# Filling TensorE's pauses with products of the identity matrix: an align, experts and attention kernel on one core

## The chip, the core and the metric

One NeuronCore of a Trainium2 chip runs the whole program. TensorE multiplies matrices (stationary operand loaded first, then the moving operand streamed; results in PSUM, eight banks), VectorE, ScalarE and GpSimd (POOL in the profile) work elementwise, and SyncE (SP) issues most DMAs. Each engine works through its own queue in program order; semaphores tie them together. The metric is the time on the device in microseconds, the median of several executions.

## The reference, cut to what matters

There are 8 batches of 100 tokens with 512 features, and a context of 722 rows per batch. Four layers follow each other, all in float32.

```python
# layer 1: align the context to the tokens
D = sqrt(max(aa + bb - 2 * ctx @ ln(x).T, 0))        # distances, 722 x 100
R = dtw_cost(D); path = backtrack(R)                 # dynamic time warping
x = x + zeros(100, 512).at[j_idx].add(ctx[i_idx])    # path products
# layer 2: 16 experts, the best 3 per token
gate = top3(softmax(ln(x) @ gate)); gate /= sum(gate)
x = x + sum_e gate_e * (relu(ln(x) @ W1[e] + b1[e]) @ W2[e] + b2[e])
# layer 3: attention of the tokens over the kept context rows and the tokens, 8 heads
x = x + softmax(mask(rms(q) @ rms(k).T / 8)) @ v @ W_out + b_out
# layer 4: feed-forward with four low-rank experts, the best 2 per token
x = x + sum_e w_e * (relu(ln(x) @ Wi.T + lora_e(ln(x))) @ Wo.T)
```

## The kernel before

The program is a chain of blocks, and a barrier of all five engines stands between two blocks (the lines of `allocator`, L48 and L49, and the line of the block itself). Inside a block each engine has its own list of instructions, written out by hand; the order on TensorE is the order of the Python calls.

`distances` (L78): VectorE normalizes the tokens, TensorE turns them (`turn`, L312), then multiplies each batch's context with them (`products`, L324) and sums squared context rows with a column of ones (`lengths`, L335). TensorE's order is: turns of batches 0 to 3, products of batch 0, turns of batches 4 to 7, lengths of batch 0, two small products, the tokens' own lengths (`pbb`, L351), and then products and lengths of batches 1 to 7. VectorE can finish no distance before it has copied `pbb` (L258). The distances go to HBM and come back in the layout of `warp`.

`warp` (L368): VectorE walks through the DTW recurrence and then through the backtrack; TensorE helps with differences of the costs and meanwhile makes the attention's keys and values.

`route` (L891): the path goes to HBM and back, TensorE multiplies it with the context rows (`along_path`, L1014, bank `px`), turns the normalized tokens (L1022), and computes the gate's logits (L1030). VectorE then finds each token's three experts and its slot in a table sorted by expert. POOL and VectorE build one-hot tables, and TensorE inverts them into slot -> token and slot -> gate with 24 products into `ptab` (L1049). POOL gathers the first three tiles of tokens with them, and the block ends.

`experts` (L1165): per tile of 128 slots TensorE turns the tokens (`ptx`, L1240), multiplies with W1 (`phid`, L1257) and W2 (`py`, L1265).

`attend_full` is skipped unless a batch keeps more than 128 context rows. `attend` (L1338): VectorE normalizes the tokens, TensorE turns them (L1452), makes value rows (L1462), queries and keys (L1475), head means (`mean_of`, L1484, bank `sum_b`), and then goes through the heads. `feed_forward` ends the program.

`res["ident"]` is a 128 x 128 float32 identity that POOL writes at the start (L182, L185).

Of the kernel before, what the change touches and what calls it, by code (L numbers as in the profile page):

```python
# [13 lines left out]
B, S, D = 8, 100, 512  # L14
C = 722
P = 128
# [26 lines left out]
def allocator(nc, ctx):  # L43
    used = []

    def clear():

        nc.clear_and_free_semaphores(used)  # L48
        nc.all_engine_barrier()  # L49
    ctx.callback(clear)  # L50

    def sb(name, shape, dt=FP32):
        return ctx.enter_context(nc.sbuf_tensor(name, shape, dt))

    def pb(name, shape):

        n = 1
        for m in shape[1:]:
            n *= m
        bank = ctx.enter_context(nc.psum_tensor(name, [P, 512], FP32))[0:shape[0], 0:n]  # L60
        return bank if len(shape) == 2 else bank.rearrange("p (a b) -> p a b", b=shape[2])

    def sem(name):
        used.append(nc.alloc_semaphore(name))
        return used[-1]
    return sb, pb, sem


def make_linker(eng, sem):

    def link(ins):
        sem[1] += 1
        ins.then_inc(sem[0], 1)
        eng.wait_ge(sem[0], sem[1])
    return link


def distances(nc, io, res):  # L78

    ctx = ExitStack()  # L80
    with ctx:
        sb, pb, sem = allocator(nc, ctx)
        x_sb, ident = res["x"], res["ident"]
# [17 lines left out]
        pbb = [pb(f"pbb{i}", [P, 512]) for i in range(2)]  # L101
# [201 lines left out]
        @block.tensor  # L303
        def _(pe):
            pe.wait_ge(id1, 1)
            pe.wait_ge(on, 1)
            def turn(b):
                pe.wait_ge(xl_ok, b + 1)
                if b >= 2:
                    pe.wait_ge(xt_ok, b - 1)  # L310
                for k in range(KD):
                    ins = pe.transpose(tp[b % 2][:, k, 0:S], xl[:, b, k * P:(k + 1) * P], ident[0:S, 0:S])  # L312
                ins.then_inc(tp_ok, 1)

            def products(b):
                pe.wait_ge(ct_in[b % NCT], 16 * (b // NCT + 1))
                if b < 2:
                    pe.wait_ge(xt_ok, (1, B)[b])
                for t in range(CT):
                    r, q = TR[t], t % TPT  # L320
                    if q == 0 and b >= 2:
                        pe.wait_ge(d2_ok, 2 * b + t // TPT - 3)
                    for k in range(KD):
                        ins = pe.matmul(pd[b % 2][t // TPT][0:r, q * S:(q + 1) * S], cT[b % NCT][:, k, TO[t]:TO[t] + r],  # L324
                                        xlT[:, k, b * S:(b + 1) * S], start=k == 0, stop=k == KD - 1)
                    if q == TPT - 1:
                        ins.then_inc(pd_ok, 1)

            def lengths(b):

                pe.wait_ge(cs_ok, b + 1)
                if b >= 2:
                    pe.wait_ge(aa_ok, b - 1)
                for t in range(CT):
                    ins = pe.matmul(pa[b % 2][0:TR[t], t:t + 1], cs[b % 2][:, TO[t]:TO[t] + TR[t]], ones[:, 0:1], start=True, stop=True)  # L335
                ins.then_inc(aa_mm, 1)

            for b in range(B // 2):
                turn(b)
            products(0)  # L340
            for b in range(B // 2, B):
                turn(b)
            lengths(0)
            pe.wait_ge(tri_ok, 2)
            pe.wait_ge(kept_ok, 1)
            pe.matmul(prk[:, :], lower[:, :], kept[:, :, :].rearrange("p t b -> p (t b)"), start=True, stop=True).then_inc(rk_ok, 1)
            pe.matmul(ptk[:, :], onesb[:, :], kept[:, :, :].rearrange("p t b -> p (t b)"), start=True, stop=True).then_inc(rk_ok, 1)
            for g in range(2):
                if g == 0:
                    pe.wait_ge(lens_ok, 1)  # L350
                pe.matmul(pbb[g][:, 0:400], ones[0:S, :], lens[:, 4 * g:4 * g + 4, :].rearrange("p b s -> p (b s)"),  # L351
                          start=True, stop=True).then_inc(bb_mm, 1)
            for n in range(1, B):
                if n >= AHEAD:
                    lengths(n)
                products(n)
                if n < AHEAD:
                    lengths(n)
# [532 lines left out]
def route(nc, io, res):  # L891

    ctx = ExitStack()
    with ctx:
        sb, pb, sem = allocator(nc, ctx)
        x_sb, ctx_rows, ident, ones = res["x"], res["ctx_rows"], res["ident"], res["ones"]
# [33 lines left out]
        ptab = pb("ptab", [P, 3 * NT])  # L930
        over_ok, tile_ok, of_ok, in_ok, tab_mm, idx_ok, kept_rows = (sem(n) for n in (
            "over_ok", "tile_ok", "of_ok", "in_ok", "tab_mm", "idx_ok", "kept_rows"))
        px = [pb(f"px{i}", [S, D]) for i in range(2)]
        pt = [pb(f"pt{i}", [P, KD, P]) for i in range(2)]
        pl = pb("pl", [S, B, E_N])
        prank = pb("prank", [S, B * E_N])
# [2 lines left out]
        pathf_ok, px_ok, x_ok, var_ok, st_ok, xn_ok = (sem(n) for n in ("pathf_ok", "px_ok", "x_ok", "var_c", "st_c", "xn_ok"))  # L939
# [4 lines left out]
        p_out = [sem(f"p_out{b}") for b in range(B)]  # L944
# [59 lines left out]
        @block.tensor  # L1004
        def _(pe):
            def along_path(b):

                pe.wait_ge(res["rows_in"][b], 32)
                pe.wait_ge(pathf_ok, b + 1)
                if b >= 2:  # L1010
                    pe.wait_ge(x_ok, b - 1)
                for t in range(CT):
                    r = CR[t]
                    ins = pe.matmul(px[b % 2][:, :], pathf[0:r, b % NPF * CT + t, :], ctx_rows[0:r, b * CT + t, :], start=t == 0, stop=t == CT - 1)  # L1014
                ins.then_inc(px_ok, 1)

            def turn(b):
                pe.wait_ge(xn_ok, b + 1)
                if b >= 2:
                    pe.wait_ge(xnT_ok, b - 1)  # L1020
                for k in range(KD):
                    ins = pe.transpose(pt[b % 2][:, k, 0:S], xn[:, b, k * P:(k + 1) * P], ident[0:S, 0:S])  # L1022
                ins.then_inc(pt_ok, 1)

            def logits(b):
                if b == 0:
                    pe.wait_ge(gate_in, 16)
                pe.wait_ge(xnT_ok, b + 1)
                for k in range(KD):
                    ins = pe.matmul(pl[:, b, :], xnT[b % 2][:, k, :], gate_w[:, k, :], start=k == 0, stop=k == KD - 1)  # L1030
                ins.then_inc(pl_ok, 1)


            for n in range(B + 2):
                if n < B:
                    along_path(n)
                if 1 <= n <= B:
                    turn(n - 1)
                if n >= 2:
                    logits(n - 2)  # L1040
            pe.wait_ge(hot_ok, 1)
            pe.wait_ge(cs_ok, 2)
            pe.matmul(prank[:, :], before[:, :], chosen[:, :, :].rearrange("p b e -> p (b e)"), start=True, stop=True).then_inc(rank_ok, 1)
            pe.matmul(ptot[:, :, :].rearrange("p b e -> p (b e)"), ones[0:S, 0:S], chosen[:, :, :].rearrange("p b e -> p (b e)"), start=True, stop=True).then_inc(rank_ok, 1)
            pe.wait_ge(of_ok, 2)
            for i in range(KB):
                if i % B == 0:
                    pe.wait_ge(in_ok, i // B + 1)
                ins = pe.matmul(ptab[:, :], in_tile[:, i, :], of_tile[:, i, :, :].rearrange("p c t -> p (c t)"), start=i == 0, stop=i == KB - 1)  # L1049
            ins.then_inc(tab_mm, 1)  # L1050

        @block.scalar
        def _(act):
# [284 lines left out]
def attend(nc, io, res):  # L1338

    ctx = ExitStack()  # L1340
    with ctx:
        sb, pb, sem = allocator(nc, ctx)
        x_sb, ident, lat, att = res["x"], res["ident"], res["lat"], res["att"]
# [27 lines left out]
        bank = [pb(f"ba{i}", [P, D]) for i in range(8)]  # L1371
        turn_b, val_b, qk_b, sum_b = bank[0:2], bank[2:4], bank[4:7], bank[7]
# [73 lines left out]
        def _(pe):  # L1446
            def turn(b):
                pe.wait_ge(lat_ok, b + 1)
                if b >= 2:
                    pe.wait_ge(ln_ok, b - 1)  # L1450
                for k in range(KD):
                    ins = pe.transpose(turn_b[b % 2][:, k * P:k * P + S], lat[:, b, k * P:(k + 1) * P], ident[0:S, 0:S])  # L1452
                ins.then_inc(t_mm, 1)
# [116 lines left out]
            def spread_weights(k):  # L1570
# [5 lines left out]
                    pe.wait_ge(lt_ok, 1)  # L1576
                pe.matmul(bank[1 - k][:, 0:NH2], res["ones"][0:S, :], res["wdiag"][k].rearrange("p b s -> p (b s)"), start=True, stop=True).then_inc(wb_mm, 1)

            turn(0)
            turn(1)  # L1580
            value_rows(0)
# [17 lines left out]
            for p in range(PAIRS + PB):  # L1599
                b, r = p // PB - 1, p % PB  # L1600
# [932 lines left out]
```

## Time and profile before

| | us |
|---|---|
| median of 3 runs | 1213.69 (1210.82 to 1214.38) |
| profiled execution, its own time | 1209.31 |
| its span | 1207.6 |
| TensorE (PE) busy in it | 1046.7 |
| VectorE (DVE) busy | 460.6 |
| mean granted TensorE clock | 0.937 of full |

The profile shows one execution. "PE" is the matmuls, "PEld" the weight loads, which overlap them. A float32 product appears as two records, a transpose as one. The granted clock has two levels, 1.00 (2.4 GHz) and 0.50 (1.2 GHz). In rows in order of time, the bracket at the end gives the idle time of the engine ahead of the row and what ended it.

### The profile page before, as it was taken

How to read it: one execution, taken by the hardware profiler on the slowest of the kernel's cores; microseconds unless marked ns; L12 is line 12 of the kernel's file. 1: busy time of each engine (PE TensorE's matmuls, PEld its weight loads, DVE VectorE, ACT ScalarE, POOL GpSimd, SP SyncE). 2: the span in 40 equal slices, each digit the busy share in tenths (PEclk: the TensorE clock that was granted, in tenths of full speed). 3: DMA queues.
4: the chain of work that ended last, by engine and by line, in shares of the span. 5: the costliest groups of instructions: out<-in, count | busy, mean ns of one | idle time of the engine just before them, and what ended most of it. 6: DMA issues, size and time to landing. Idle time of an engine off the chain costs nothing. (4 is left out here: it accounts for less than half of the span.)

```text
span 1207.6 us, 16936 instructions
## 1 busy us (share of the span) xinstructions
PE 1046.7 (87%) x5202; PEld 673.3 (56%) x5203; DVE 460.6 (38%) x1698; ACT 336.9 (28%) x802; POOL 225.3 (19%) x341
## 2 busy tenths in 40 slices
PE   6967679946926999999999999929999999999997
PEld 5963235522426777677767667615446665555554
DVE  6848888883570000000000000036765463121212
ACT  4424756770001222222222222214245431000000
POOL 0863021110021121112111111110030001111211
PEclk9888799967956999999999999969999999999999
DMA  8877005128405475766586555560011005000000
GB/s 302 226 163 225 1 1 182 54 98 217 155 14 174 131 252 188 272 195 231 182 297 216 182 182 182 174 190 16 1 69 72 1 1 157 1 1 0 14 14 28
DMA packets 71761, 152.81 MB, mean 127 GB/s; under 512 B 12026, under 2 KB 16258, under 8 KB 70870
## 3 DMA queue, kind: packets, MB, share of 16 engines
q1 hardware_dynamic: 63454, 131.21, 32.0%
q0 software_dynamic: 6928, 17.04, 6.3%
q10 hardware_dynamic: 1320, 3.84, 1.1%
q8 instruction: 28, 0.46, 0.2%
q14 instruction: 31, 0.25, 0.1%
HBM read 131.83 MB, written 20.25 MB: 126 GB/s over the span
## 5 line engine op out<-in xcount | busy, mean ns | idle before, releaser
L1288 ACT ACTIVATE att<-phid,b 128x128 f32<-128x128 f32 x216 | 79.4, 368 | 307.8 <-PE phid L1257 307.8
L1310 DVE TENSOR_TENSOR att<-py,att 128x512 f32<-128x512 f32 x27 | 18.7, 692 | 369.1 <-PE py L1265 369.1
L1257 PEld LDWEIGHTS phid<-tiles,shared 128*128 128x128 f32 x896 | 111.5, 192 | 37.4 <-issue 37.4
L1257 PEld LDWEIGHTS phid<-tiles,Wmem 128*128 128x128 f32 x832 | 105.4, 195 | 38.9 <-issue 38.9
L1257 PE MATMUL phid<-tiles,shared 128*128 x896 | 114.4, 276 | 1.1 <-issue 0.2
L1257 PE MATMUL phid<-tiles,Wmem 128*128 x832 | 108.2, 279 | 5.5 <-issue 4.5
L1265 PE MATMUL py<-shared,att 128*128 128x512 f32 x224 | 110.0, 593 | 0.0
L1265 PE MATMUL py<-Wmem,att 128*128 128x512 f32 x208 | 102.2, 593 | 0.0
L2347 PE MATMUL acc<-tiles 128*128 128x400 f32 x256 | 90.6, 505 | 0.0
L2413 DVE SCALAR_TENSOR_TENSOR tiles<-bf,shared 128x400 f32<-128x400 f32 x64 | 32.4, 568 | 129.9 <-PE bf L2332 129.6
L2306 PE MATMUL bf<-shared,Wmem 128*128 128x400 f32 x192 | 70.0, 501 | 2.0 <-PEq L49 1.3
L1332 POOL DMA_INDIRECT sum_d<-att,to_row x27 | 43.1, 1595 | 144.4 <-DVE att L1313 144.4
L2347 PEld LDWEIGHTS acc<-tiles 128*128 128x128 f32 x256 | 47.1, 190 | 40.4 <-issue 8.6
L1014 PE MATMUL px<-ctx_rows,cost_mem 128*100 128x512 f32 (+1 forms) x96 | 44.2, 613 | 20.9 <-DVE cost_mem L1072 20.9
L2256 POOL TENSOR_TENSOR tiles<-tiles 128x400 f32<-128x400 f32 x32 | 32.4, 1033 | 153.4 <-DVE tiles L2413 153.4
L2306 PEld LDWEIGHTS bf<-shared,Wmem 128*128 128x128 f32 x192 | 36.1, 190 | 29.9 <-issue 2.0
L877 DVE TENSOR_TENSOR_SCAN cost_mem<-reach_mem,cost_mem,enter 128x93 bf16<-128x93 bf16 x115 | 47.3, 411 | 11.8
L1752 DVE RECIPROCAL shared<-shared 128x400 f32<-128x400 f32 x16 | 42.4, 2652 | 20.9 <-ACT shared L1659 20.7
L2273 ACT COPY outT<-acc 128x400 f32<-128x400 f32 x4 | 1.8, 494 | 172.4 <-PE acc L2347 172.4
L1475 PE MATMUL ba<-shared,Wmem 128*128 128x400 f32 x128 | 46.1, 504 | 2.6 <-DVE qT L1755 1.6
L203 POOL TENSOR_SCALAR Wmem<-slots_row,pos_k 128x128 bf16<-128x128 f32 x48 | 39.5, 843 | 22.5 <-DVE pos_k L137 22.5
L1265 PEld LDWEIGHTS py<-shared,att 128*128 128x128 f32 x224 | 36.1, 192 | 13.4 <-issue 13.4
(382 smaller groups left out, 1638.9 us busy)
## 6 DMA issues: line engine op xcount, KB each, us to landing
Wmem<-in_W SPq DMA_DIRECT2D x16, 2048.0 KB, 14.1
shared<-in_W SPq DMA_DIRECT2D x16, 2048.0 KB, 12.1
cT<-in_ctxT SPq DMA_DIRECT2D x8, 1444.0 KB, 9.4
ctx_rows<-in_ctx SPq DMA_DIRECT2D x8, 1280.0 KB
Wmem<-in_Wkv SPq DMA_DIRECT2D x2, 2048.0 KB, 9.1
att<-in_b SPq DMA_DIRECT2D x16, 256.0 KB, 14.3
tiles<-in_WoT SPq DMA_DIRECT2D x4, 1024.0 KB, 14.6
Wmem<-in_WiT SPq DMA_DIRECT2D x3, 1024.0 KB, 7.1
```

Source lines behind the costliest of these rows:

```text
L203: pool.tensor_scalar(sel[:, b, t, :], slots_row[:, :], pos[:, t, b:b + 1], None, ALU.is_equal)
L877: dve.tensor_tensor_scan(walk[:, q, 1:NO], code[:, q, :], enter[:, :], walk[:, q, 0:1], ALU.mult, ALU.max).then_inc(scanned_r, 1)
L1014: ins = pe.matmul(px[b % 2][:, :], pathf[0:r, b % NPF * CT + t, :], ctx_rows[0:r, b * CT + t, :], start=t == 0, stop=t == CT - 1)
L1257: ins = pe.matmul(ph[j % NH][:, :], W1[u][:, k, j * P:(j + 1) * P], xgT[:, bass.ds(w, 1), k * P:(k + 1) * P].rearrange("p o t -> p (o t)") ...
L1265: ins = pe.matmul(py[:, :], hT[:, j - 2, :], W2[u][:, j - 2, :], start=j == 2, stop=j == HJ + 1)
L1288: act.activation(hT[:, j, :], ph[j % NH][:, :], ACT.Relu, bias=b1[:, bass.ds((e + u) * HJ + j, 1)]).then_inc(relu_ok, 1)
L1332: pool.indirect_dma_start(out=res["sum_d"], out_offset=bass.IndirectOffsetOnAxis(ap=to_row[:, 0:1], axis=0), in_=y[:, :], in_offset=None, ...
L1475: ins = pe.matmul(qk_b[j % 3][:, 0:NH2], w, lnT[:, k, g * NH2:(g + 1) * NH2], start=k == 0, stop=k == KD - 1)
L1752: link(dve.reciprocal(inv[j % 2][:, :], inv[j % 2][:, :]))
L2256: pool.tensor_tensor(hs[i % 4][:, :], h1[i % 4][:, :], h2[i % 2][:, :], ALU.add).then_inc(hs_ok, 1)
L2306: pe.matmul(bank[i % NBK][:, 0:NT4], Wi[k][:, f * P:(f + 1) * P], xT[:, k, g * NT4:(g + 1) * NT4], start=k == 0, stop=False)
L2347: ins = pe.matmul(acc[k][:, 0:NT4], WoT[:, f, k * P:(k + 1) * P], hs[i % 4][:, :], start=f == 0, stop=f == FJ - 1)
```

## The change

A helper issues `n` products of a square matrix with itself into a bank. It is called at seven places with the identity: in `distances` three times into `pbb[0]`, in `route` three times into a `px` bank, in `attend` once into `sum_b`. Each of these banks is started afresh by the next real product into it. In `route` three waits are put ahead of them: for the first path block in HBM (`p_out[0]`), and, ahead of the 36, for all updates of x (`x_ok`) and for VectorE's slot comparison (`over_ok`). The `px` banks are declared with 128 partitions instead of 100, and the old name is a slice of them.

```diff
+def keep_awake(pe, bank, square, n):
+
+    for i in range(n):
+        pe.matmul(bank[:, 0:P], square[:, :], square[:, :], start=True, stop=True)
@@ distances, tensor
+            keep_awake(pe, pbb[0], ident, 18)
             for b in range(B // 2):
+                if b == 2:
+                    keep_awake(pe, pbb[0], ident, 8)
                 turn(b)
+            keep_awake(pe, pbb[0], ident, 10)
             products(0)
@@ route
-        px = [pb(f"px{i}", [S, D]) for i in range(2)]
+        px_whole = [pb(f"px{i}", [P, D]) for i in range(2)]
+        px = [whole[0:S, :] for whole in px_whole]
@@ route, tensor
+            pe.wait_ge(p_out[0], 16)
+            keep_awake(pe, px_whole[1], ident, 18)
             for n in range(B + 2):
                 if n < B:
                     along_path(n)
@@
             pe.matmul(ptot[:, :, :].rearrange("p b e -> p (b e)"), ones[0:S, 0:S], chosen[:, :, :].rearrange("p b e -> p (b e)"), start=True, stop=True).then_inc(rank_ok, 1)
+            pe.wait_ge(x_ok, B)
+            pe.wait_ge(over_ok, 1)
+            keep_awake(pe, px_whole[0], ident, 36)
             pe.wait_ge(of_ok, 2)
             for i in range(KB):
                 if i % B == 0:
                     pe.wait_ge(in_ok, i // B + 1)
                 ins = pe.matmul(ptab[:, :], in_tile[:, i, :], of_tile[:, i, :, :].rearrange("p c t -> p (c t)"), start=i == 0, stop=i == KB - 1)
             ins.then_inc(tab_mm, 1)
+            keep_awake(pe, px_whole[0], ident, 40)
@@ attend, tensor
+            keep_awake(pe, sum_b, ident, 18)
             turn(0)
             turn(1)
             value_rows(0)
```

TensorE's order at the start of the distances, before (`tpa` holds turned tokens, `pd` the products of batch 0; each row gives a line, what it writes and reads, its shape and how many there are in a row):

```order
L2503 ISA
L303 UNCONDITIONAL_BRANCH
L312 MATMUL tpa<-ident,Wmem 128x100 x16
L324 MATMUL pd<-xlT,cT 121x100 x8
L324 MATMUL pd<-xlT,cT 120x100 x16
```

And now:

```order
L2521 ISA
L309 UNCONDITIONAL_BRANCH
L81 MATMUL pbb<-ident 128x128 x18
L318 MATMUL tpa<-ident,Wmem 128x100 x8
L81 MATMUL pbb<-ident 128x128 x8
L318 MATMUL tpa<-ident,Wmem 128x100 x8
L81 MATMUL pbb<-ident 128x128 x10
L330 MATMUL pd<-xlT,cT 121x100 x8
L330 MATMUL pd<-xlT,cT 120x100 x16
```

The four turns stand in two pairs now, with the identity's products ahead of each pair and behind the second. TensorE's order around the slot table's products and the barrier (the branches), before:

```order
L1043 MATMUL prank<-chosen,before 100x128
L1044 MATMUL ptot<-chosen,ones 100x128
L1049 MATMUL ptab<-ctx_rows,reach_mem 128x102 x24
L894 UNCONDITIONAL_BRANCH
L1236 UNCONDITIONAL_BRANCH
L1240 MATMUL ptx<-ident,xg_sb 128x128 x8
```

And now:

```order
L1056 MATMUL prank<-chosen,before 100x128
L1057 MATMUL ptot<-chosen,ones 100x128
L81 MATMUL px<-ident 128x128 x36
L1065 MATMUL ptab<-ctx_rows,reach_mem 128x102 x24
L81 MATMUL px<-ident 128x128 x40
L904 UNCONDITIONAL_BRANCH
L1253 UNCONDITIONAL_BRANCH
L1257 MATMUL ptx<-ident,xg_sb 128x128 x8
```

36 products stand ahead of the table's, and 40 between the table's last and the barrier that all engines wait for.

## Rows read from the trace of the kernel before

**Rows 1.** Page, part 2: TensorE's busy tenths in 40 slices of the span.

```profile
PE   6967679946926999999999999929999999999997
```

**Rows 2.** Stretches: from:to, length, busy us (records) by engine, clock, DMA share, GB/s.

```profile
14.40:20.00 5.60, 5.53 (x27) 5.53 (x28) 5.15 (x13) 2.71 (x2) 0.00 (x0) 1.00 1.03 404
...
76.50:81.50 5.00, 0.00 (x0) 0.00 (x0) 1.25 (x4) 0.71 (x1) 0.00 (x0) 1.00 0.64 134
...
86.20:91.70 5.50, 5.45 (x83) 5.45 (x84) 4.11 (x28) 2.33 (x18) 3.55 (x13) 0.50 1.05 349
91.80:92.50 0.70, 0.66 (x15) 0.48 (x12) 0.56 (x5) 0.40 (x4) 0.00 (x0) 1.00 1.08 266
...
283.30:286.30 3.00, 2.98 (x4) 1.25 (x5) 0.54 (x2) 0.00 (x0) 0.00 (x0) 0.50 0.68 136
...
334.20:334.80 0.60, 0.00 (x1) 0.01 (x1) 0.60 (x2) 0.60 (x1) 0.00 (x0) 0.50 0.00 0
...
359.50:370.10 10.60, 10.55 (x48) 10.32 (x48) 1.08 (x1) 0.00 (x0) 0.00 (x0) 0.50 0.00 0
378.30:385.30 7.00, 5.94 (x27) 5.58 (x27) 1.42 (x2) 1.83 (x5) 0.00 (x0) 0.50 0.73 233
...
805.60:811.90 6.30, 5.26 (x13) 2.73 (x14) 5.80 (x17) 2.81 (x9) 0.00 (x0) 0.50 0.93 304
```

**Rows 3.** TensorE in order of time: start us, us, what, records [idle <-releaser].

```profile
7.87 1.57 PE L312 MATMUL tpa<-ident,Wmem 100*128 100x100 f32 x8 [7.87 <-DVE Wmem L218]
10.94 1.60 PE L312 MATMUL tpa<-ident,Wmem 100*128 100x100 f32 x8 [1.50 <-ACT xlT L280]
14.47 7.97 PE L324 MATMUL pd<-xlT,cT 128*121 128x100 f32 x48 [1.94 <-DMA cT<-in_ctxT]
22.27 0.85 PE L312 MATMUL tpa<-ident,Wmem 100*128 100x100 f32 x8
...
26.92 5.20 PE L324 MATMUL tpa<-xlT,cT 128*121 128x100 f32 x48
...
768.66 2.84 PE L1257 MATMUL phid<-tiles,shared 128*128 x24
771.34 1.02 PE L1265 MATMUL py<-shared,att 128*128 128x512 f32 x2
```

**Rows 4.** POOL's identity, and VectorE's copy of the tokens' lengths, in order of time.

```profile
2.16 0.29 POOL L185 TENSOR_SCALAR_AFFINE_SELECT ident<-ident 128x128 f32<-128x128 f32 x1
...
26.45 1.25 DVE L258 COPY bb<-pbb 128x400 f32<-128x400 f32 x2 [4.89 <-PE pbb L351]
```

**Rows 5.** Path block's issue, path products; wait at the barrier ahead (us, times, longest).

```profile
278.41 0.39 SPq L955 DMA_DIRECT2D reach_mem<-path  x1
...
283.32 12.02 PE L1014 MATMUL px<-ctx_rows,cost_mem 128*100 128x512 f32 x24 [20.93 <-DVE cost_mem L1072]
...
DVE one_e L1065 <- PEq L49: 1.8, 1, 1.8
```

**Rows 6.** POOL's first slot table and TensorE's slot table, in order of time.

```profile
352.74 1.55 POOL L991 TENSOR_TENSOR ctx_rows<-ctx_rows 100x816 f32<-100x816 f32 x1 [76.50 <-DVE ctx_rows L1146]
...
359.55 10.57 PE L1049 MATMUL ptab<-ctx_rows,reach_mem 100*128 100x102 f32 x48 [14.55 <-POOL ctx_rows L995]
```

**Rows 7.** TensorE at the first expert, in order of time.

```profile
378.38 1.94 PE L1240 MATMUL ptx<-ident,xg_sb 128*128 128x128 f32 x8 [8.25 <-PEq L49]
381.30 4.85 PE L1257 MATMUL phid<-tiles,Wmem 128*128 x24 [0.98 <-ACT att L1281]
```

**Rows 8.** VectorE's and TensorE's first work in the attention, in order of time.

```profile
801.49 1.29 DVE L884 BATCH_NORM_STATS2 stats_l<-x_res 100x6 f32<-100x512 f32 x2 [5.33 <-PEq L49]
...
805.64 1.59 PE L1452 MATMUL ba<-ident,tiles 100*128 100x100 f32 x8 [22.36 <-DVE tiles L1747]
808.23 5.51 PE L1462 MATMUL ba<-Wmem,shared 128*100 128x512 f32 x8 [1.00 <-ACT shared L1637]
...
814.26 3.60 PE L1462 MATMUL ba<-Wmem,shared 128*100 128x512 f32 x8
```

## The prediction, made before the changed kernel ran

> **What bounds the kernel now.** I read the page's slices first, then the waits of each engine, then TensorE's own order of time, and last the granted clock of the stretches behind each pause. From the 14th of 40 slices (392 us) to the end TensorE is busy in nine tenths and more of nearly every slice, so there its speed alone counts [rows 1]. Ahead of that it pauses: for the layer norm and the first transfer, for the two DTW passes (VectorE), for the path, for the slot tables, for the gathers, and once more ahead of the attention. Behind each of these pauses it works at half speed (1.2 GHz): the clock column stands at 0.50 at four of the five places of the change [rows 2]. At the fifth, 14.4 us, it reads 1.00, but the records show the half: 27 of the first 48 took 5.6 us and the other 21 the 2.4 that were left, and 48 take 5.20 later [rows 2, 3]. TensorE is busy at half speed for 5.5, 3.0, 10.6, 5.9 and 5.3 us at these places [rows 2], 30.3 us together. At full speed that is 15.1 us less: the ceiling of this change, 1.25% of the span. The Trainium skill, "TensorE: Matmul & The Clock Gate", Part 1 (The HAM clock gate), puts the ramp below 1% of a typical kernel's span, which would be a ceiling of 12 us here; the trace shows a little more, since this kernel pauses so often.
>
> **What the change adds.** 148 products of the identity with itself: 18, 8 and 10 in the distances, 18 ahead of the path products, 36 ahead of the slot table's products, 40 behind them, 18 ahead of the attention. Nothing reads their banks, nothing is removed, and no other engine's order moves. The three waits added are for things done before the next real product can start. What can cost is TensorE's queue: a real product stands behind the fill.
>
> **Price of one.** At full speed the expert's products of this size (128 columns loaded, 128 moving, float32, two records each) go 24 records from 768.66 to 771.34: 0.112 a record, 0.225 us a product [rows 3]. At half speed the nearest row is the slot table: 24 products in 10.57 us, 0.44 us each [rows 6].
>
> **How long is a fill slow.** The trace has no such fill, so the bounds come from dense work behind a pause: half speed lasted 3.0 us from 283.3, 5.6 us from 14.4, 7.0 from 378.3 and 6.3 from 805.6, the last two with a hole of 1 us in them [rows 2]. The fill has no hole, so I take 4.0 us, nearest to the 3.0; the ends are 3.0 and 6.8. Then 18 products take 9.1 x 0.44 = 4.0 us and 8.9 x 0.225 = 2.0 us, together 6.0 us (5.5 to 7.4); 36 take 10.1 us (9.6 to 11.4).
>
> **Distances.** The identity is there at 2.45 us [rows 4]. 18 products end at 8.5 us, where the first turns stood at 7.87 (0.6 late); eight turns at full speed, 0.85 us as at 22.27 instead of 1.57, to 9.4 [rows 3]; 8 products, 1.8 us, to 11.2, where ScalarE's copy let the next turns go at 10.94 (0.3 late) [rows 3]; turns to 12.1; 10 products, 2.25 us, to 14.4, and the DMA lets the first products go at 14.47. These then take 5.2 us, as the series at 26.92, instead of 7.97: 2.7 us [rows 3]. Is it hidden? VectorE sat idle for 4.89 us until the sums that stand behind these products on TensorE [rows 4], so it moves ahead with them, and its results go on to the cost transfer and the DTW. The profiled run was slow there for 5.6 us; a run that is slow for 3.0 gains 1.5. I take 2.3 (late fill: 1.4; best 2.7).
>
> **Path products.** The fill may start at 278.4, when the first path block has landed and SP issues the next [rows 5]; 6.0 us end at 284.4, 1.1 late against 283.32. Two series took 12.02 us; two at full speed, at twice the 3.0 us that were slow, are 1.5 shorter. Net 0.4 here, 1.7 in a run that is slow for 5.6 us, and with a fill of 7.4 us a loss of 0.9. In the slice behind them (302 to 332 us) TensorE is at nine tenths [rows 1], so it counts in full. I take 0.9.
>
> **Slot table.** The 36 products are let go by the comparison that also lets POOL go at 352.74, and POOL's last table lets the real ones go at 359.55 [rows 6]. 352.6 + 10.1 = 362.7, 3.2 late. At full speed 48 records x 0.112 = 5.4 us instead of 10.57: end 368.1 instead of 370.12, so 2.0 us (3.0 us slow: 2.5; 6.8 us: 0.7).
>
> **First expert.** Behind the table POOL gathers, and the stage's barrier lets TensorE go at 378.38, 8.26 us after the table's end [rows 6, 7]. 40 products take 9.0 us, so TensorE now comes last to the barrier. The barrier itself takes under 1.8 us (VectorE's wait at the one before, where ScalarE came last) [rows 5]; I take 1.0. Start 10.0 us behind the table: a loss of 1.7. If the clock holds, the turns and copies ahead of the first expert product are about 0.6 shorter and its 24 records take 2.84 instead of 4.85 us [rows 3, 7]: 2.6 back, net 0.9. Whether it holds across the barrier and the 1 us hole behind the turns, rows of both kinds bear on: it stood for 5.0 us of idleness from 76.5, and was down at 334.2, when TensorE had been idle for 1.4 us behind small products [rows 2]. If it falls, the term is -1.7. I take 0.6, nearer to holding, since the fill is dense up to the barrier.
>
> **Attention.** The fill starts with the block at 801.5 and ends at 807.5, 1.9 late against 805.64. Turn and copy then let the value rows go at 809.6 instead of 808.23; they take 3.6 instead of 5.51 us [rows 8]; end 813.1 against 813.6: 0.5 us (1.0 to -0.6).
>
> **Sum.** 2.3 + 0.9 + 2.0 + 0.6 + 0.5 = 6.3 us. The profiled execution took 1209.31 us for a span of 1207.6 (1.7 around it) and would take 1203.0; it is 4.4 below the median of the three timed runs, 1213.69, from which I count: 1207.4 us. The best ends of all terms give 2.7 + 1.7 + 2.5 + 0.9 + 1.0 = 8.8: 1204.9.
>
> **Rivals.**
> 1. The fills end late. If each start takes the 6.8 us of the long rows and the clock falls over the expert's barrier, the terms are 1.4, -0.9, 0.7, -1.8, -0.6: together -1.2, 1214.9 us; between this and the forecast lies a gain of 1 to 3.5. For it: two of the four rows are over 6 us, and at all places but the last two fills of the distances the fill outlasts its pause even in my reckoning. Against: these two rows have holes, the fill has none. It can't be told from no change.
> 2. Slower: products of the identity don't lift the clock. One operand in every cell's work is zero nearly everywhere, and so it is with the slot table (ones and zeros times few values), which stayed at 0.50 for all its 10.6 us, longer than any other dense stretch [rows 2]. Then each fill runs at 0.44: in the distances 2.5 + 7.9 + 1.6 + 3.5 + 1.6 + 4.4 = 21.5 against 14.5, 7.0 late; path 278.4 + 7.9, 3.0 late; table 352.6 + 15.8, 8.9 late; 40 x 0.44 + 1.0 against 8.26, 10.3 late; attention 801.5 + 7.9, 3.8 late. Together +33, 1247 us. It decides once the fills stay slow for more than about 7 us. Against: products with one-hot operands (86.2 to 91.7, a hundred narrow ones) were followed by 1.00 [rows 2], and the slot table moves 102 columns over 100 rows, fewer than the expert's products. The Trainium skill, "TensorE: Matmul & The Clock Gate", Part 4 (PE-mode transpose), says that transpose-mode work doesn't bring the full clock; the trace agrees as far as the turns from 378.38 ran at 0.50, but the fill is issued as plain products. By that rule carried over to the identity the time would be this rival's.
>
> **Chances.** Forecast (a gain of 3.7 to 9) 0.66; a larger gain, because timed runs pay more for slow starts than the profiled one, 0.04; rival 1, 0.24; rival 2, 0.06. A measurement of this kernel tells 0.3%, 3.6 us, from no change: faster 0.70, same 0.24, slower 0.06. The range 1203.4 to 1213.0 takes in the best ends with 1.5 us of scatter, and most of rival 1.
>
> **What will show it.** Right: records of identity products from 2.5 us, the clock up before 14.5, 283, 359 and 378 us, px series of 5.2 us from the first, the table's 48 records in 5.4 us, the barrier ahead of the experts ended by TensorE. Single steps wrong: a fill still running at 15 or 286 us; the table at 10 us again; the first expert's 24 records at 4.8 us; VectorE's wait of 4.89 us no shorter, or its gain eaten by a transfer ahead of 76 us. The whole is wrong if the identity records keep 0.22 us each.

## The result, and the profile after

The changed kernel takes 1209.34 us (median of 9 runs, 1207.20 to 1210.96) against 1213.69 for the kernel before (9 runs, 1210.82 to 1217.00): 4.35 us less, a ratio of 0.9963 with a 95% interval of 0.9950 to 0.9976. Timed again beside the last experiments it stood at 0.9968 (0.9955 to 0.9981). The forecast was 1207.4 us, a gain of 6.3; the range 1203.4 to 1213.0 holds the time.

The two profiled executions hide this: the changed kernel's took 1209.34 us, span 1207.7, its own median; that of before took 1209.31, span 1207.6, 4.4 under its median and under every one of the 84 timed runs of this kernel (1210.82 was the fastest). Places can be compared in them, ends can't.

TensorE in order of time, changed kernel (start us, us, line, operation, out<-in, shapes, records [idle before <-releaser]):

```profile
2.49 6.52 PE L81 MATMUL pbb<-ident 128*128 128x128 f32 x36 [2.49 <-POOL ident L191]
8.85 0.85 PE L318 MATMUL tpa<-ident,Wmem 100*128 100x100 f32 x8
9.54 1.97 PE L81 MATMUL pbb<-ident 128*128 128x128 f32 x16
...
12.04 2.42 PE L81 MATMUL pbb<-ident 128*128 128x128 f32 x20
14.98 5.29 PE L330 MATMUL pd<-xlT,cT 128*121 128x100 f32 x48 [0.52 <-DMA cT<-in_ctxT]
...
278.18 6.90 PE L81 MATMUL px<-ident 128*128 128x128 f32 x36 [16.29 <-DMA path<-ctx_rows]
284.92 10.47 PE L1025 MATMUL px<-ctx_rows,cost_mem 128*100 128x512 f32 x24
...
352.76 11.15 PE L81 MATMUL px<-ident 128*128 128x128 f32 x72 [7.71 <-DVE ctx_rows L1163]
363.75 5.50 PE L1065 MATMUL ptab<-ctx_rows,reach_mem 100*128 100x102 f32 x48
369.08 9.12 PE L81 MATMUL px<-ident 128*128 128x128 f32 x80
379.13 1.07 PE L1257 MATMUL ptx<-ident,xg_sb 128*128 128x128 f32 x8 [0.93 <-PEq L49]
381.56 2.94 PE L1274 MATMUL phid<-tiles,Wmem 128*128 x24 [1.36 <-ACT att L1298]
...
801.04 6.59 PE L81 MATMUL ba<-ident 128*128 128x128 f32 x36 [18.75 <-PEq L49]
807.47 0.85 PE L1469 MATMUL ba<-ident,tiles 100*128 100x100 f32 x8
809.64 3.65 PE L1479 MATMUL ba<-Wmem,shared 128*100 128x512 f32 x8 [1.32 <-ACT shared L1655]
```

The row of TensorE's busy tenths answers to [rows 1]:

```profile
PE   8966679937949999999999999949999999999997
```

The real work runs at full speed at all five places: 5.29 us for the first distance products and 10.47 for two series of path products [rows 3, 5], 5.50 for the slot table [rows 6], 2.94 for the first expert's records [rows 7], 3.65 for the value rows [rows 8]. It also starts later: 0.5, 1.6, 4.2, 0.75 and 1.4 us. The first of these is the context's transfer, which comes after the fill has ended (0.52 us of waiting for it); the others are the fills.

The granted clock of stretches of the fills and of the table (from:to, length, busy us (records), clock, DMA share, GB/s):

```profile
278.20:283.60 5.40, 5.40 (x25) 0.50 0.96 220
283.80:286.80 3.00, 3.00 (x17) 1.00 0.68 128
352.80:358.70 5.90, 5.90 (x28) 0.50 0.00 1
358.90:363.70 4.80, 4.80 (x45) 1.00 0.00 0
363.75:369.20 5.45, 5.45 (x51) 1.00 0.01 3
...
378.10:379.10 1.00, 0.10 (x1) 1.00 0.00 0
379.10:386.00 6.90, 5.13 (x36) 1.00 0.75 226
801.10:805.90 4.80, 4.80 (x23) 0.50 0.69 201
```

The granted clock rose from 1.2 to 2.4 GHz while TensorE did nothing but products of the identity, and it held over the barrier ahead of the experts. But the fills ran at half for 4.8 to 5.9 us, and the one ahead of the table went on for 4.2 us after POOL had let the table go.

VectorE ahead of the distances' sums, TensorE's last distance products, and VectorE at the start of the DTW (same columns):

```profile
24.29 0.57 DVE L264 COPY bb<-pbb 128x400 f32<-128x400 f32 x1 [2.61 <-PE pbb L361]
...
68.21 5.27 PE L330 MATMUL tpa<-xlT,cT 128*121 128x100 f32 x48
...
85.59 0.21 DVE L850 TENSOR_TENSOR ctx_rows<-ctx_rows 128x46 f32<-128x46 f32 x1 [3.29 <-DMA cost_mem<-dist]
...
85.99 0.37 DVE L854 TENSOR_TENSOR_SCAN ctx_rows<-ctx_rows,cost_mem 128x46 f32<-128x46 f32 x1
```

And in the kernel before:

```profile
71.22 5.27 PE L324 MATMUL tpa<-xlT,cT 128*121 128x100 f32 x48
...
86.61 0.21 DVE L840 TENSOR_TENSOR ctx_rows<-ctx_rows 128x46 f32<-128x46 f32 x1 [3.47 <-DMA cost_mem<-dist]
...
87.01 0.31 DVE L844 TENSOR_TENSOR_SCAN ctx_rows<-ctx_rows,cost_mem 128x46 f32<-128x46 f32 x1
```

VectorE's wait of 4.89 us [rows 4] is now 2.61. TensorE ends the distances 3.0 us sooner than in the profile before, and yet the DTW starts only 1.0 sooner; in both kernels it is the cost transfer that VectorE waits for last. That raised the first question of the experiments.

### The profile page after: what moved, and what is told of

It is laid out like the page before. It is cut to its first block and busy times, and to the rows that moved or that the text cites. A ratio compares the mean times of both kernels' runs of the same rounds, so it can differ in the third digit from the quotient of the medians.

```text
span 1207.7 us, 17529 instructions
## 1 busy us (share of the span) xinstructions
PE 1074.1 (89%) x5498; PEld 702.9 (58%) x5499; DVE 460.0 (38%) x1698; ACT 336.7 (28%) x802; POOL 224.6 (19%) x341
## 5 line engine op out<-in xcount | busy, mean ns | idle before, releaser
L887 DVE TENSOR_TENSOR_SCAN cost_mem<-reach_mem,cost_mem,enter 128x93 bf16<-128x93 bf16 x115 | 47.2, 411 | 11.8
L81 PE MATMUL px<-ident 128*128 128x128 f32 x188 | 27.2, 317 | 24.0 <-DMA path<-ctx_rows 16.3
## 6 DMA issues: line engine op xcount, KB each, us to landing
Wmem<-in_W SPq DMA_DIRECT2D x16, 2048.0 KB, 14.2
cT<-in_ctxT SPq DMA_DIRECT2D x8, 1444.0 KB, 11.8
```

Source lines behind the costliest of these rows:

```text
L887: dve.tensor_tensor_scan(walk[:, q, 1:NO], code[:, q, :], enter[:, :], walk[:, q, 0:1], ALU.mult, ALU.max).then_inc(scanned_r, 1)
```

## The experiments

Ratios are to runs of the kernel before on the same chip, with 95% intervals; gains in us are differences of the medians. A part of 1 us is too small for these, so each experiment's profile is also read by places: a place that an experiment doesn't touch is another sample of the kernel before or of the changed one. The table after the experiments collects them.

**The parts alone: distances.** Edit: the changed kernel without the fills of the other places.

```diff
-            pe.wait_ge(p_out[0], 16)
-            keep_awake(pe, px_whole[1], ident, 18)
-            pe.wait_ge(x_ok, B)
-            pe.wait_ge(over_ok, 1)
-            keep_awake(pe, px_whole[0], ident, 36)
-            keep_awake(pe, px_whole[0], ident, 40)
-            keep_awake(pe, sum_b, ident, 18)
```

> Only the 36 products ahead of the distances (18, 8 and 10) are in. Theory A (the prediction's term: what TensorE gains there reaches the end): 2.3 us less than before, 1.4 to 2.7. Theory B (the cost transfers are next late: TensorE ends the distances about 3 us sooner, but the stores of the distances and SP's loads of the cost take their time, and the DTW starts 1 us sooner or less and ends 0.2 us sooner): 0 to 1 us less; the profile shows TensorE's last distance product about 73.5 us and the DTW's first step at 86 us or later. With either, the path products and everything behind them stand as in the kernel before.

1213.45 us against 1215.41, 2.0 us less; ratio 0.9983 (0.9964 to 1.0002). The size fits theory A; the interval alone doesn't exclude B, the places below do more.

**Path products and attention alone.** Edit: the fills of 18 ahead of these two stay, the others go.

> Only the 18 products ahead of the path products and the 18 ahead of the attention are in. Theory A (the prediction's terms): 0.9 + 0.5 = 1.4 us less than before. Theory B (both fills end 1.6 to 1.8 us after the work was ready, as the profile of the changed kernel shows, and give back only that): 0.5 us less or nothing; the profile shows the first path product 1.6 us late and the third sample's product at the time of the kernel before, and the attention's group products 0 to 0.5 us sooner counted from the attention's first instruction.

1215.02 us, 0.4 less; ratio 0.9994 (0.9975 to 1.0013). The size fits theory B; A's 1.4 lies inside the interval too. In the attention the fill started 1.55 us after VectorE's first instruction instead of with it (805.93 against 804.38) and made the group's products later than in the kernel before.

**Slot table alone.** Edit: only the 36 products stay.

> Only the 36 products ahead of the slot table are in, none behind it. Theory A (the prediction's term): 2.0 us less than before. Theory B (the fill ends 4.2 us late, as in the profile of the changed kernel, and the table's products take 5.5 us): 0.9 us less. With either, the clock falls in the wait for the gathers and the first expert's 24 records take about 4.8 us again.

1214.06 us, 1.35 less; ratio 0.9989 (0.9973 to 1.0006), an interval that holds both theories. In its profile the table ends 1.06 us sooner, counted from the rank products ahead of it: theory B, half the forecast term.

**Slot table and first expert.** Edit: the 36 and the 40 stay.

> The 36 products ahead of the slot table and the 40 behind it are in, nothing else. Theory A (the prediction's terms, 2.0 + 0.6): 2.6 us less than before. Theory B (0.9 from the table, 1.1 from the first expert, counted in the profile of the changed kernel): 2.0 us less. Theory C (the whole gain of 4.35 us comes from here, because the profile of before was of a run with a quick start behind the barrier): 3.5 us or more less.

1213.48 us, 1.9 less; ratio 0.9978 (0.9962 to 0.9994). The size is theory B's 2.0. The interval (0.7 to 4.6 us less) excludes neither A's 2.6 nor C's 3.5; against both speak the places below, 1.05 for the table and 0.5 for the first expert. The three disjoint parts give 2.0 + 0.4 + 1.9 = 4.3 us, the whole gain of 4.35; each of them is known to about 2 us only, so that they agree so closely is in part luck.

**Shorter fills.** If the loss is lateness, fewer products should bring more.

```diff
-            keep_awake(pe, px_whole[1], ident, 18)
+            keep_awake(pe, px_whole[1], ident, 12)
-            keep_awake(pe, px_whole[0], ident, 36)
+            keep_awake(pe, px_whole[0], ident, 18)
-            keep_awake(pe, px_whole[0], ident, 40)
+            keep_awake(pe, px_whole[0], ident, 34)
-            keep_awake(pe, sum_b, ident, 18)
+            keep_awake(pe, sum_b, ident, 12)
```

> The changed kernel with shorter fills: 12 products for 18 ahead of the path products, 18 for 36 ahead of the slot table, 34 for 40 behind it, 12 for 18 ahead of the attention; the distances as changed. Theory A (the fills only end too late; the clock is up before they end, within 4.2 us): products left out at 0.225 us each come back in full, 1.35 + 4.05 + 0.75 (all the lateness at the barrier) + 1.35 = 7.5 us less than the changed kernel, so about 11.8 us less than before. Theory B (a fill of 12 or 18 is too short in many runs, and the real products start at half speed again): between 0 and 4 us less than the changed kernel.

1202.03 us against 1215.68, 13.65 less; ratio 0.9873 (0.9844 to 0.9901). Theory A, and more than it forecast: the gain grows by 9.3 us over the changed kernel's, where it had 7.5. That is three times the gain, with 112 products in place of 148. Its profile:

```profile
351.86 5.68 PE L81 MATMUL px<-ident 128*128 128x128 f32 x36 [7.72 <-DVE ctx_rows L1163]
358.68 5.60 PE L1065 MATMUL ptab<-ctx_rows,reach_mem 100*128 100x102 f32 x48 [1.14 <-POOL ctx_rows L1006]
364.12 7.78 PE L81 MATMUL px<-ident 128*128 128x128 f32 x68
372.83 1.07 PE L1257 MATMUL ptx<-ident,xg_sb 128*128 128x128 f32 x8 [0.93 <-PEq L49]
375.23 4.57 PE L1274 MATMUL phid<-tiles,Wmem 128*128 x24 [1.34 <-ACT att L1298]
```

The table now waits for POOL (1.14 us) and not for the fill, and still runs at full speed. The last row shows the other risk: here the clock fell behind the barrier (0.50 from 375.4 to 378.7 us), and the first expert's records took 4.57 us, as they do without a fill.

**Transposes in place of products.** The Trainium skill, "TensorE: Matmul & The Clock Gate", Part 4 (PE-mode transpose), says that transpose-mode work doesn't bring the full clock.

```diff
-        pe.matmul(bank[:, 0:P], square[:, :], square[:, :], start=True, stop=True)
+        pe.transpose(bank[:, 0:P], square[:, :], square[:, :])
```

> The changed kernel with its 148 fill products issued as transposes of the identity, all else the same. Theory A (the rule that transpose-mode work doesn't bring the full clock holds): the fills keep about 0.44 us each and end late everywhere, as the prediction's second rival worked out: 25 to 33 us more than before. Theory B (the clock asks only how busy the array is): as the changed kernel, with records of 0.11 us once a fill has run 4 to 5 us.

One run, 1211.21 us. Its profile ahead of the slot table, and the clock of these stretches:

```profile
356.08 6.93 PE L81 MATMUL px<-ident 128*128 128x128 f32 x36 [7.71 <-DVE ctx_rows L1163]
362.92 5.60 PE L1065 MATMUL ptab<-ctx_rows,reach_mem 100*128 100x102 f32 x48
```

```profile
356.10:361.80 5.70, 5.70 (x27) 0.50 0.02 4
361.90:362.90 1.00, 1.00 (x10) 1.00 0.00 0
363.00:368.40 5.40, 5.40 (x50) 1.00 0.00 0
368.40:372.90 4.50, 4.49 (x42) 1.00 0.23 65
377.00:385.00 8.00, 7.02 (x32) 0.50 0.78 254
```

TensorE had been idle for 7.7 us, did nothing but transposes for 5.8, and the clock rose in their midst. So the Trainium skill's rule doesn't hold here, for float32 transposes of the identity. Theory A falls; B holds where the fill is long enough. A transpose is one record, 0.21 us at half speed and 0.11 at full, half of a product, so the fills are shorter. The 18 ahead of the path products (281.51 to 285.6) ended before the clock was up, which came at 290.2 us. The 18 ahead of the attention (802.01 to 805.9) just reached it: 1.00 from 805.6, but back at 0.50 from 809.0 to 812.4, and the value rows took 5.34 us. The 40 behind the table ended 4.0 us ahead of the barrier's release, and the clock fell at 375.5.

**A delay put into the distances.** It asks how much of TensorE's time there reaches the DTW.

```diff
+                if n == B - 1:
+                    keep_awake(pe, pbb[0], ident, 14)
                 products(n)
```

> The changed kernel with 14 more products of the identity, 3.15 us at full speed, on TensorE ahead of the last sample's distance products. It asks whether TensorE or the transfers are late there. Theory A (TensorE sets the DTW's start): 3.2 us more than the changed kernel, and the DTW starts 3.2 us later counted from TensorE's first product. Theory B (the transfers set it, with 2 us of slack on TensorE, as the changed kernel's profile has it: TensorE 3.0 us sooner, DTW 1.0 us sooner): 1.2 us more than the changed kernel or less.

1213.71 us against 1215.68: ratio 0.9982 (0.9965 to 1.0000), so 1.7 to 2.4 us more than the changed kernel. In its profile TensorE ends the distances at 77.82 us, 3.5 later than the mean of seven profiles with the distances' fills (74.34), and the DTW starts at 88.04, 2.2 later than theirs (85.80). Between the theories: most of a delay on TensorE passes on to the DTW. That the rest, some 1.3 us, is slack is not shown, for the DTW's start alone scatters by 1.7 us among those seven profiles.

**Short, and nothing behind the table.** Edit: the kernel with shorter fills, with the 34 products left out.

> The kernel with shorter fills (12, 18 and 12) and with no products behind the slot table, so that TensorE is not last to the barrier ahead of the experts and the clock falls while it waits. Theory A (holding the clock over the barrier is worth more than nothing once the fill doesn't end late): 2 us more than the kernel with the 34 products behind the table. Theory B (it is worth what it was in the changed kernel, 0.5 us between the runs with the table's fill alone and those with both): 0.5 us more or less.

1203.22 us, 12.5 less than before; ratio 0.9897 (0.9868 to 0.9926). That is 1.2 us more than with the 34, between the theories, and the intervals overlap, so the times don't decide. In its profile the first expert's place (last but one row of the table of places) takes 28.7 us, against 26.5 on the mean of three profiles with 34 or 32: nearer to A.

**The changed kernel again.** No edit.

> The changed kernel itself, beside the others on one chip, so that they can be compared with it. It should stand 4.4 us under the kernel before, as when it was first timed (1.6 to 6.1 by that interval).

1211.29 us against 1214.94, 3.65 less; ratio 0.9968 (0.9955 to 0.9981). Inside the first interval, whose lower end is 2.9 us and not the 1.6 of the expectation.

**Tight fills.**

```diff
-            keep_awake(pe, pbb[0], ident, 18)
+            keep_awake(pe, pbb[0], ident, 14)
-            keep_awake(pe, pbb[0], ident, 10)
+            keep_awake(pe, pbb[0], ident, 8)
-            keep_awake(pe, px_whole[0], ident, 34)
+            keep_awake(pe, px_whole[0], ident, 32)
```

> The kernel with shorter fills, cut once more: 14, 8 and 8 products in the distances for 18, 8 and 10, and 32 behind the slot table for 34. Theory A (there still is lateness: turns of the distances 0.7 us, first products 0.3, barrier about 0.4): 0.4 to 1.2 us less than the kernel with shorter fills. Theory B (the turns and the barrier don't set what follows): no difference.

1200.72 us against 1214.94, 14.2 less than before and 10.6 less than the changed kernel on the same chip; ratio 0.9889 (0.9873 to 0.9904). It is the fastest kernel of the study. Its intervals overlap those of the kernel with shorter fills, so A and B aren't told apart. It has 104 products.

**Short, without the distances' fills.**

> The kernel with shorter fills, without the 36 products in the distances. Theory A (the distances' fills bring what they brought alone): 2.0 us more than the kernel with shorter fills. Theory B (half of TensorE's gain there is lost to the transfers, as the delayed kernel's profile suggests, 3.15 us put in and the DTW 1.8 us later): 1 to 1.5 us more.

1203.12 us, 11.8 less than before; ratio 0.9906 (0.9890 to 0.9922). Against the kernel with shorter fills (13.65 less, on another chip) 1.8 us more, against the tight one on the same chip 2.4. Nearer to A, but the intervals overlap.

**Too short.**

```diff
-            keep_awake(pe, px_whole[1], ident, 12)
+            keep_awake(pe, px_whole[1], ident, 6)
-            keep_awake(pe, px_whole[0], ident, 18)
+            keep_awake(pe, px_whole[0], ident, 8)
-            keep_awake(pe, sum_b, ident, 12)
+            keep_awake(pe, sum_b, ident, 6)
```

> The kernel with shorter fills, cut too far: 6 products ahead of the path products, 8 ahead of the slot table, 6 ahead of the attention; 34 behind the table and the distances as they were. At half speed these take 2.6, 3.5 and 2.6 us and end before the real work is ready. Theory A (a fill must last until the clock is up): the table takes 10.5 us again, the fill behind it is itself slow for 4 to 6 us and ends 2 to 3 us late at the barrier, path and attention give back 1 to 2 us each; together 9 to 12 us more than the kernel with shorter fills, near the kernel before. Theory B (some activity ahead of the work is enough): within 2 us of the kernel with shorter fills.

1213.31 us, 1.6 less than before; ratio 0.9990 (0.9974 to 1.0006): 12 us more than the kernel with shorter fills, and 10.2 more than that kernel without the distances' fills, which ran on the same chip. The time is theory A's. Its profile:

```profile
277.33 2.93 PE L81 MATMUL px<-ident 128*128 128x128 f32 x12 [17.09 <-DMA path<-ctx_rows]
282.07 10.52 PE L1025 MATMUL px<-ctx_rows,cost_mem 128*100 128x512 f32 x24 [1.81 <-DVE cost_mem L1089]
...
349.97 3.75 PE L81 MATMUL px<-ident 128*128 128x128 f32 x16 [7.71 <-DVE ctx_rows L1163]
356.80 10.57 PE L1065 MATMUL ptab<-ctx_rows,reach_mem 100*128 100x102 f32 x48 [3.07 <-POOL ctx_rows L1006]
367.16 8.97 PE L81 MATMUL px<-ident 128*128 128x128 f32 x68
377.05 1.07 PE L1257 MATMUL ptx<-ident,xg_sb 128*128 128x128 f32 x8 [0.93 <-PEq L49]
```

Eight products change nothing in the table, and the 34 behind it now start at half speed, take 8.97 us instead of 7.78, and TensorE reaches the experts 1.2 us later (2 to 3 were expected). At the attention the value rows took 5.34 us, as without a fill. One part of the theory failed in this profile: the path products ran at full speed (10.52 us) behind only 6 products and a pause of 1.81. The clock came up at 280.9 us, 0.6 after the fill's end, and the third sample's product stood 21.4 us behind the walk's last step, as early as behind the best of the longer fills (21.5) and 1.6 us earlier than without a fill. But the profiled execution took 1209.28 us, 4.0 under the median. Over the twelve runs the mean granted clock falls from 0.945 and 0.944 in the two fastest (1208.77 and this one) to 0.936 in the slowest (1218.64), so such a short fill may well miss in most of them. At which place it misses, the runs without a profile don't tell.

**All profiles by place.** Each number is a difference of start or end times in one trace, from the nearest event ahead of the fill that it doesn't move: the walk's last step, the rank products, the table's end, the attention's first instruction. The DTW is counted from the span's start, and the two special kernels (transposes, delay) are left out of its row. "Full" is the changed kernel's fill. The too short fills stand in the first row alone: theirs for the others would be 21.4, 26.3, 28.6 and 15.7.

| place | no fill | full | shorter |
|---|---|---|---|
| DTW's first step | 88.1 (87.0 to 89.0; 5) | 85.8 (85.1 to 86.7; 7, all versions) | |
| walk's end to third sample's path product | 23.0 (22.7 to 23.3; 4) | 22.7 (22.4 to 23.0; 4) | 22.0 (21.5 to 22.4; 4) |
| rank products to table's end | 26.3 (26.29 to 26.30; 3) | 25.2 (25.1 to 25.4; 5) | 21.3 (21.32 to 21.33; 4) |
| table's end to the end of the first expert's 16th `py` record | 28.2 (27.8 to 28.7; 5) | 27.7 (27.5 to 27.9; 4) | 26.5 (25.6 to 27.3; 3) |
| attention's first instruction to its group products | 16.2 (15.9 to 16.6; 4) | 16.9 (15.6 to 18.1; 4) | 14.5 (14.1 to 15.2; 4) |
| gain of all against no fill | | 3.5 | 11.7 |

In brackets the range and the number of profiles. "Shorter" is 12, 18, 34 or 32, and 12 products; its sum takes the 2.3 of the first row too. The shorter kernels were timed at 13.65 (12.0 to 19.0) and 14.2 (11.7 to 15.4), so their timed gain is up to 2.5 us above the places' 11.7, and where the rest comes from isn't shown.

## Why the prediction was right, point by point

**What bounds the kernel, and the mechanism: shown.** Half speed behind pauses was the loss, and products of the identity into unread banks take it away. The too short fills are the control: with fills that ended before the clock was up ahead of the table and the attention, the work there took its old time. Rival 2 is out by the first row of the profile after. Rival 1 is out only as it was priced (a loss of 1.2 us): the fills were slow for 4.7 to 6.0 us and not 6.8, and the clock didn't fall over the barrier. What it said of the fills is what happened, for all but the distances' ended late, and of its band of 1 to 3.5 us the upper part lies within both intervals (2.9 to 6.1, and 2.3 to 5.5). The ceiling of 15.1 us was a good measure: the tight fills were timed 14.2 faster, though the places give only 11.7.

**Duration of a slow fill: the mis-sized term.** I took 4.0 us, nearest to the shortest of four rows, because two of the others had holes; the row of 5.6 us had none and deserved more weight. In 29 fills of identity products that began slow, had no hole and lasted until the clock was up, it came 3.0 to 6.0 us after the fill's start, mean 4.8. So the ends of 3.0 and 6.8 held (the one fill with a hole of 1 us took 7.3), and the value between them was too near to the low end. One such microsecond delays the fill's end by only 0.49 us, so the sum suffered less than that.

**Distances, 2.3: right.** The first turns came at 8.85 us (8.5 forecast), the first products at 14.98 (14.47 forecast), held by the transfer. The profiles' mean gain at the DTW's start is 2.3, alone it measured 2.0, taken out of the short kernel 1.8 to 2.4. The single pair of profiles (3.0 on TensorE, 1.0 at the DTW) looked like the eaten gain that the prediction named as a failure; ten more profiles show that it was scatter: from TensorE's last distance product to the DTW's start takes between 10.5 and 13.5 us in kernels that are the same there.

**Path products, 0.9: too much, within its ends.** 0.3 by place. The fill ended 1.6 us late, not 1.1.

**Slot table, 2.0: too much.** 1.05 by place, 0.9 in the first pair: 36 products took 11.0 us and not 10.1, and the table started 4.2 late, not 3.2. The two go together: by the prediction's own prices, a fill that is slow for the measured 6.0 us takes 11.0. The table's 5.50 us were forecast as 5.4.

**First expert, 0.6: right.** 0.5 by place, 0.6 between the two kernels with the table's fill. TensorE came last to the barrier and was let go 0.93 us later (1.0 taken), and the clock held in all four profiles with 40 products. Whether it holds was the open half of this term: with 34 or 32 it held in two profiles and fell in two, the kernel with shorter fills and the too short one (0.50 from 379.9 to 383.3 us, the first expert's records 4.57 us).

**Attention, 0.5: wrong, outside its lower end of -0.6 by a little.** -0.7 on the mean of four profiles: 0 and +0.6 in two of them (16.21 and 15.62 us against 16.2), and -1.5 and -1.8 in the others (17.73 and 18.05). These two started the fill late or with a hole, which the prediction put at nothing (last section). With 12 products the gain is 1.7.

**Sum.** By place 3.5, timed 4.35 and 3.65, forecast 6.3. The 2.8 us between the places and the forecast are 0.6 path, 0.95 table, 0.1 expert and 1.2 attention. The prediction said that the fill outlasts its pause at nearly all places, and priced it. What it didn't draw from that is that the change had most of its ceiling still ahead: 112 products, three quarters of them, gave three times the gain. And some luck was in the number: the forecast's own band was a gain of 3.7 to 9, the first timing (4.35) lies just inside it, the second (3.65) and the places (3.5) just outside, and the range reaches up to 1213.0 only because it was to take in most of rival 1.

## What to carry to other kernels

At four of these places a pause of 8 to 22 us ahead of dense TensorE work cost half of the 3 to 11 us that the work then spent at half speed, and filler products won that back in full only where they ended when the real work became ready: measure the pause, fill it and no more. Too long costs every surplus product (0.225 us here). Too short gave nothing at the table and little at the attention, and did its work at the path in the one profile that shows it. At both ends a kernel can look as if the idea didn't work. Read parts of 1 us from many profiles at the place itself, counted from the nearest event that the edit doesn't move; a single pair of profiles misled here by 1.3 us.

## What the runs showed of the hardware beyond that

- Float32 transposes of the identity raised the granted clock in 5.8 us with nothing else on TensorE.
- The slot table never raised it: 10.57 us at half speed without a fill and behind 8 products, 5.50 to 5.60 us at full speed when the clock was up at its start. Why wasn't tried.
- At the attention's start a fill of 18 products began 1.55 us late in one of four profiles (path products and attention alone) and had a hole of 1 us in another, that of the kernel with the delay:

```profile
803.41 0.98 PE L81 MATMUL ba<-ident 128*128 128x128 f32 x3 [19.35 <-PEq L49]
805.40 6.45 PE L81 MATMUL ba<-ident 128*128 128x128 f32 x33 [1.01 <-issue]
```

  TensorE waited for nothing that the trace shows. The instruction queues' fetches don't tell these two from the others: counted from the attention's first instruction, queue 14 fetched three pieces in each of the 14 profiles, at -3.9 to -3.0, at -1.4 to -0.1 and at 0.2 to 0.3 us. The cause stays open.
- The scatter of this kernel's times sits on VectorE and the transfers as well: the walk took 94.8 to 95.3 us in ten profiles and 96.3 to 96.4 in four.
